# Channel sums of squares as two fp32r passes instead of one fp32 product, with four weight places and two places for squares

## The chip, the cores and the metric

The kernel runs on one NeuronCore of one Trainium2 chip. The metric is the device time of one execution in microseconds. The median of three executions before the change is 2409.48 us (2405.78 to 2413.56).

## What is computed

The input x holds 16 images of 768 channels by 32 x 32 pixels in float32. Two residual layers follow one another:

```python
# layer 0
h = transpose(group_norm(x))                       # b, h, w, c
h = gelu(layer_norm(h @ W1.T + b1, g1, beta1))     # layer norm over the 768 channels
h = gelu(layer_norm(h @ W2.T + b2, g2, beta2))
x = x + (h @ W3.T + b3)
# layer 1
se = mean_hw(group_norm(x)) @ W.T + b              # squeeze
x = x + group_norm(x) * hardsigmoid(se)            # excite
```

Group norm has 32 groups over channels and pixels. Everything is float32.

## The kernel before

**Tiling.** The 768 channels lie as 6 planes of 128 partitions, the 1024 pixels of an image as two tiles of 512. A block is three planes of one tile, 128 x 1536 elements. The images go in 8 pairs, and a pair is six jobs: roles 0 and 1 are the first product of the two images, roles 2 and 3 the second, roles 4 and 5 the third. Job n has role n % 6 in pair n // 6.

**Products.** TensorE works in fp32r, with each operand split into a high part and the rest: `a_hi` is made by ScalarE (L728), `a_lo` by VectorE (L999), and each 128-channel product is three matmuls, hi by hi (L658), lo weights by hi (L660), hi weights by lo (L661). Roles 0 to 3 are "fast" jobs. They use a seven-product scheme of block matrices: 7 steps, with sums of input blocks (`t_sum`, L1025) and of output blocks (`add`, L1034). Roles 4 and 5 are "plain", with 8 steps. A step is 27 matmuls of 128 x 512: three planes (`c`), three outputs (`o`), three terms. The bank of PSUM that a step writes must have been read by `copy_out` (L705) or `add`, which `bank_free` waits for.

**Layer norm of the fast jobs.** The weights are centred, so the mean is zero and only the sum of squares over the channels is needed. ScalarE squares the four blocks of the output into `sq` (L718), VectorE adds the planes into `sqsum`, one row per tile of 512 pixels (`square_sum`, L1047, ten instructions of 128 x 512 per job), and TensorE sums over the 128 partitions with a column of ones in `ln_sum` (L572): a true float32 product, which the trace shows as two instructions. There are 32 fast jobs with two tiles each: 64 such products. The rest of the chain is `ln_var` on ScalarE (L736), a DMA that turns the row (L435), the power -0.5 on GpSimd (L967), a DMA to DRAM (L440), and a DMA that spreads the row over the partitions into `bc` (L448), from which VectorE normalises (L1058) and ScalarE applies GELU (L744).

**Order.** Each engine's order is written out by hand, by job and step, and nothing is reordered. The layer norm of job n-1 is done in job n ("late" in the code): tile 0 is summed by TensorE in step 2 ahead of plane 2, tile 1 in step 3 ahead of plane 1 (`small_at`). All roles from 1 to 4 have such a late layer norm. In a fast job VectorE runs step 1: t_sum 2, square_sum 2, low 2 (role 1: one piece of the squeeze of an earlier image behind it); step 2: t_sum 3, square_sum 3, low 3 (role 1: the six small operations of `gate`); step 3: add 0, low 4, t_sum 4. ScalarE runs step 1: copy_out 3 of the job before, high 2, square 3; step 2: copy_out 0, high 3, ln_var 0; step 3: ln_var 1, high 4, square 0 (role 1 and 2: also `excite`, L759, which scales half an image and issues its output DMAs).

**Weights.** They are split once, kept in DRAM, and streamed through `wr`, a ring of W_SLOTS places of 1152 KB; `load_chunk` (L415) on the SyncE queue waits for the end of the step that last used the place. In a fast job step k issues the load for step k + 4. SyncE's queue is in order too, and holds the DMAs of the layer norm, the images, the residuals and the rows of the squeeze weights.

**Squares.** `sq` has one place of 128 x 1536, so `square` waits until `square_sum` has consumed the squares before:

```python
wait(act, sq_used, 4 * fasts(n) + no)
```

Of the kernel before, what the change touches and what calls it, by code (L numbers as in the profile page):

```python
# [6 lines left out]
F32 = mybir.dt.float32  # L7
# [34 lines left out]
W_SLOTS = 5  # L42
# [117 lines left out]
def program(nc, x, W1, b1, g1, beta1, W2, b2, g2, beta2, W3, b3, LW, Lb, out):  # L160
# [9 lines left out]
    with ctx:  # L170
# [17 lines left out]
        sq = sb("sq", [P, HALF, TOK])  # L188
        sqsum = sb("sqsum", [P, TILES, TOK])
        bc = sb("bc", [P, TILES, TOK])  # L190
# [58 lines left out]
        def xs_plane(t):  # L249
# [3 lines left out]
        sq_flat = sq[:].rearrange("p t n -> p (t n)")  # L253
        rows_a = [sq_flat[:, 0:C], sq_flat[:, C:2 * C], bc[:].rearrange("p a n -> p (a n)")[:, 0:C],
                  sqsum[:].rearrange("p a n -> p (a n)")[:, 0:C], sq_flat[:, 0:C], sq_flat[:, C:2 * C]]
# [51 lines left out]
        b_read = sem("b_read")  # L307
        ln_made = sem("ln_made")
# [61 lines left out]
        def _(sp):  # L370
# [88 lines left out]
            def load_lw(im, first, end):  # L459
                q = im // 2  # L460
                for r in range(first, end):
                    if im % 2 == 0:
                        if r == 0:
                            sp.wait_ge(sq_used, 4 * fasts(6 * q + 5))
                            sp.wait_ge(norm_ready, 4 * fasts(6 * q + 5))
                            sp.wait_ge(ln_made, 2 * fasts(6 * q + 5))
                        if r >= 4:
                            sp.wait_ge(z_ready, T * im + r - 3)
                    elif r == 0:
                        sp.wait_ge(xstat_ready, 24 * (q + 2))  # L470
                    elif r >= 4:
                        sp.wait_ge(z_ready, T * im + r - 3)
                    sp.dma_start(lw_row(im, r), lw_v[:, r, :]).then_inc(lw_loaded[r], 16)
# [10 lines left out]
            for n in range(JOBS):  # L484
                q, r = n // 6, role(n)
                nxt = q + 1 < PAIRS
                for k in range(1, steps(n) + 1):
                    if n == 0 and k in (5, 6):
                        store_w1(k)
# [19 lines left out]
                    if fast(n):  # L509
                        last = chunk_at(n, k) + 4  # L510
                        held = n == 1 and 4 <= k < FAST
                        for i in range(2 * FAST if n == 1 and k == FAST else last, last if held else last + 1):
                            if i == 2 * FAST + 2:
                                pieces = store_pieces(pieces, N_W2)
                            if i >= FAST:
                                load_chunk(i)
                    elif (r, k) in ((4, 1), (5, 6), (5, 7), (5, 8)) and nxt:
                        load_chunk(32 * (q + 1) + {1: 0, 6: 1, 7: 2, 8: 3}[k])
# [11 lines left out]
                    if r == 5:  # L530
                        if k == 1:
                            load_lw(2 * q, 0, 4)
                            if not nxt:
                                sp.wait_ge(op_ready, first_op(n - 1) + 4)
                                sp.dma_start(lw_all, lw_v).then_inc(end_loaded, 16)
                        if k == 4:
                            spread_means(2 * q)
                        if k == 5:
                            load_lw(2 * q, 4, 6)
# [20 lines left out]
        def _(pe):  # L560
# [8 lines left out]
            def ln_sum(n, tile):  # L569
                claim("small", ln_read, 2 * fasts(n) + tile + 1)  # L570
                pe.wait_ge(sq_used, 4 * fasts(n) + tile + 3)
                nc.tensor.matmul(small[0:1, :], ones[:, 0:1], sqsum[:, tile, :], start=True, stop=True).then_inc(ln_made, 1)  # L572
# [119 lines left out]
        def _(act):  # L692
# [15 lines left out]
            def square(n, no):  # L708

                i = (0, 3, 1, 2)[no]  # L710
                wait(act, sq_used, 4 * fasts(n) + no)
# [6 lines left out]
                nc.scalar.activation(sq[:], block(target(n), i), ACT.Square).then_inc(sq_ready, 1)  # L718

            def high(n, j):  # L720
# [7 lines left out]
                nc.scalar.activation(a_hi[:, m % OPS], operand(n, j), ACT.Copy).then_inc(hi_ready, 1)  # L728

# [51 lines left out]
            def take_half2(no):  # L781
                c, h = divmod(no, 4)
                act.wait_ge(half_ready, no + 1)
                if c == 0:
                    act.wait_ge(w1_ready, W_SLOTS)
                else:
                    act.wait_ge(piece_ready, FAST * c)
# [34 lines left out]
            def job_fast(n):  # L822
                q, r = n // 6, role(n)
                late = n > 0 and fast(n - 1)
                for k in range(1, FAST + 1):
# [3 lines left out]
                    if k == 1:  # L829
# [3 lines left out]
                        if late:  # L833
                            square(n - 1, 3)
                        if n == 0:
                            high_w1(2)
                    if k == 2:
                        copy_out(n, 0)
                        high(n, 3)
                        if late:  # L840
                            ln_var(n - 1, 0)
# [47 lines left out]
            def job_plain(n):  # L889
                q, r = n // 6, role(n)  # L890
                nxt = q + 1 < PAIRS
                for k in range(1, PLAIN + 1):
                    if k == 1:
# [3 lines left out]
                        if r == 4:  # L897
                            square(n - 1, 3)
                    if r == 4 and k in (2, 3):
                        ln_var(n - 1, k - 2)  # L900
# [94 lines left out]
        def _(dve):  # L995
# [40 lines left out]
            def square_sum(n, no):  # L1036
# [4 lines left out]
                if first:  # L1041
                    wait(dve, ln_made, 2 * fasts(n) + tile - 1)
                terms = [(sq[:, 0, :], sq[:, 1, :]), (total, sq[:, 2, :])] if first else \
                    [(total, sq[:, o, :]) for o in range(HALF)]
# [8 lines left out]
                dve.nop(nofuse=True).then_inc(sq_step, 1)  # L1053

# [227 lines left out]
            def job_fast(n):  # L1282
# [3 lines left out]
                for k in range(1, FAST + 1):  # L1286
# [13 lines left out]
                    if k == 2:  # L1300
                        t_sum(n, 3)
# [8 lines left out]
                    if k == 3:  # L1310
                        if r == 0:
                            gn_var(1, prev)
                        add(n, 0)
                        if r == 0:
# [31 lines left out]
            def job_plain(n):  # L1346
# [3 lines left out]
                for k in range(1, PLAIN + 1):  # L1350
# [11 lines left out]
                    if k == 2:  # L1362
                        if r == 4:
                            square_sum(n - 1, 3)
# [5 lines left out]
                    if k == 3:  # L1370
                        if r == 5:
# [77 lines left out]
            low(0, 0)  # L1449
            t_sum(0, 1)  # L1450
# [57 lines left out]
```

## Time and profile before

| | |
|---|---|
| median of 3 executions | 2409.48 us |
| the profiled execution, device time | 2405.86 us |
| its span, first to last instruction | 2404.1 us |
| mean granted TensorE clock | 0.982 of full |
| TensorE busy | 96% of the span |
| VectorE busy | 77% |
| ScalarE busy | 57% |
| GpSimd busy | 4% |
| DMA queues | 232 GB/s on average |

Two microseconds of the device time lie outside the span. The engine lines of the page give busy time; the records of successive matmuls overlap, so the spacing of their starts tells what one costs.

### The profile page before, as it was taken

How to read it: one execution, taken by the hardware profiler on the slowest of the kernel's cores; microseconds unless marked ns; L12 is line 12 of the kernel's file. 1: busy time of each engine (PE TensorE's matmuls, PEld its weight loads, DVE VectorE, ACT ScalarE, POOL GpSimd, SP SyncE). 2: the span in 40 equal slices, each digit the busy share in tenths (PEclk: the TensorE clock that was granted, in tenths of full speed). 3: DMA queues.
4: the chain of work that ended last, by engine and by line, in shares of the span. 5: the costliest groups of instructions: out<-in, count | busy, mean ns of one | idle time of the engine just before them, and what ended most of it. 6: DMA issues, size and time to landing. Idle time of an engine off the chain costs nothing.

```text
span 2404.1 us, 26315 instructions
## 1 busy us (share of the span) xinstructions
PE 2296.4 (96%) x9876; PEld 1825.6 (76%) x9876; DVE 1856.3 (77%) x2208; ACT 1371.7 (57%) x1480; POOL 102.3 (4%) x108
## 2 busy tenths in 40 slices
PE   5879999999999999999999999999999999999995
PEld 4767787777877778777887678777787777777784
DVE  7887778787787878786878777787678787787755
ACT  3667535764367734776356754477535773377721
POOL 0000000000000000000000000000000000000000
PEclk8989999999999999999999999999999999999997
DMA  5687757667577657765587565956757666677633
GB/s 223 241 299 238 260 185 302 225 213 265 184 263 247 245 186 273 250 245 201 193 307 251 184 233 192 344 191 201 274 190 281 231 231 228 216 269 258 204 134 118
DMA packets 175086, 557.55 MB, mean 232 GB/s; under 512 B 32496, under 2 KB 40944, under 8 KB 141680
## 3 DMA queue, kind: packets, MB, share of 16 engines
q1 hardware_dynamic: 149808, 508.65, 59.2%
q10 hardware_dynamic: 25152, 47.21, 5.6%
q8 instruction: 79, 1.29, 0.2%
q14 instruction: 47, 0.39, 0.0%
HBM read 483.94 MB, written 71.74 MB: 231 GB/s over the span
## 4 chain that ended last, share of the span: by engine, by line
PE 43%; issue 36%; DVE 10%; DMA 6%; ACT 3%; POOL 2%; SPq 0%; ACTq 0%; POOLq 0%; DVEq 0%
PE products L658 14%; PE products L660 14%; PE products L661 14%; DMA xs<-in_x 2%; DMA bc<-r_dram 2%; DVE grp L1058 2%; POOL scal L967 1%; DMA r_dram<-scal 1%; DVE a_lo L999 1%; DVE grp L1025 1%; DVE grp L1072 1%; PE small L572 1%; DVE ystat L1081 1%; ACT a_hi L728 1%; ACT grp L705 1%
## 5 line engine op out<-in xcount | busy, mean ns | idle before, releaser
L658 PE MATMUL products<-a_hi,wr 128*128 128x512 f32 x3168 | 1256.4, 397 | 41.0 <-DVE grp L1034 20.7
L660 PE MATMUL products<-a_hi,wr 128*128 128x512 f32 x3168 | 1239.4, 391 | 0.0
L661 PE MATMUL products<-a_lo,wr 128*128 128x512 f32 x3168 | 1238.3, 391 | 0.0
L658 PEld LDWEIGHTS products<-a_hi,wr 128*128 128x128 f32 x3168 | 598.5, 189 | 229.2 <-issue 103.3
L999 DVE TENSOR_TENSOR a_lo<-grp,a_hi 128x1536 fp32r<-128x1536 f32 x288 | 505.4, 1755 | 312.3 <-ACT a_hi L728 307.2
L661 PEld LDWEIGHTS products<-a_lo,wr 128*128 128x128 f32 x3168 | 598.0, 189 | 126.6
L660 PEld LDWEIGHTS products<-a_hi,wr 128*128 128x128 f32 x3168 | 598.8, 189 | 118.8
L728 ACT ACTIVATE a_hi<-grp 128x1536 fp32r<-128x1536 f32 x288 | 426.9, 1485 | 441.4 <-PE products L661 222.4
L744 ACT ACTIVATE grp<-grp,vec 128x512 f32<-128x512 f32 x384 | 284.2, 804 | 189.6 <-DVE grp L1058 189.6
L1058 DVE TENSOR_TENSOR grp<-grp,bc 128x1536 f32<-128x1536 f32 x128 | 220.9, 1752 | 71.2 <-DMA bc<-r_dram 71.1
L718 ACT ACTIVATE sq<-grp 128x1536 f32<-128x1536 f32 x128 | 190.2, 1486 | 140.3 <-DVE sqsum L1047 116.0
L705 ACT ACTIVATE grp<-products,vec 128x512 f32<-128x512 f32 x384 | 234.4, 684 | 2.2 <-DMA out<-grp 2.2
L1025 DVE TENSOR_TENSOR grp<-grp 128x1536 f32<-128x1536 f32 x128 | 224.4, 1753 | 4.1 <-DVE sqsum L1047 3.2
L1047 DVE TENSOR_TENSOR sqsum<-sqsum,sq 128x512 f32<-128x512 f32 x256 | 176.9, 691 | 19.1 <-ACT sq L718 12.4
L1034 DVE TENSOR_TENSOR grp<-products,grp 128x1536 f32<-128x1536 f32 x96 | 168.1, 1751 | 3.6 <-PE products L661 3.1
L1072 DVE SCALAR_TENSOR_TENSOR grp<-products,vec,grp 128x512 f32<-128x512 f32 x192 | 131.8, 742 | 21.8 <-PE products L661 21.8
L967 POOL TENSOR_TENSOR scal<-scal 128x4 f32<-128x4 f32 x64 | 81.5, 1273 | 1433.6 <-DMA scal<-bc 1433.6
L759 ACT ACTIVATE grp<-grp,scal 128x1024 f32<-128x1024 f32 x90 | 105.0, 1230 | 61.0 <-DVE scal L1166 59.3
L1081 DVE BATCH_NORM_STATS2 ystat<-grp 128x6 f32<-128x512 f32 x192 | 119.8, 681 | 0.0
L736 ACT ACTIVATE bc<-small,scal 1x512 f32<-1x512 f32 x64 | 43.1, 673 | 124.2 <-PE small L572 116.7
L752 ACT ACTIVATE grp<-grp,scal 128x1536 f32<-128x1536 f32 x61 | 99.0, 1672 | 10.8 <-DVE scal L1135 10.8
L1089 DVE BATCH_NORM_STATS2 xstat<-xs 128x6 f32<-128x512 f32 x84 | 53.8, 682 | 28.7 <-DMA xs<-in_x 28.7
(100 smaller groups left out, 565.7 us busy)
## 6 DMA issues: line engine op xcount, KB each, us to landing
wr<-w_dram SPq DMA_DIRECT2D x249, 1152.0 KB, 8.7
grp<-in_x SPq DMA_DIRECT2D x64, 768.0 KB, 12.9
grp<-in_x SPq DMA_DIRECT2D x32, 1536.0 KB, 13.4
out<-grp ACTq DMA_DIRECT2D x60, 768.0 KB, 7.6
xs<-in_x SPq DMA_DIRECT2D x42, 512.0 KB, 8.2
bc<-r_dram SPq DMA_DIRECT2D x64, 256.0 KB, 5.0
xs<-in_L_conv_W SPq DMA_DIRECT2D x35, 384.0 KB, 14.1
sq<-in_L_conv_W SPq DMA_DIRECT2D x32, 384.0 KB, 4.0
```

What stands on the lines that cost most here:

```text
L658: nc.tensor.matmul(acc, hi, a_hi[:, a, c, :], start=(fresh and c == 0), stop=False, skip_group_check=True)
L660: nc.tensor.matmul(acc, lo, a_hi[:, a, c, :], start=False, stop=False, skip_group_check=True)
L661: mm = nc.tensor.matmul(acc, hi, a_lo[:, a, c, :], start=False, stop=(c == HALF - 1), skip_group_check=True)
L705: nc.scalar.activation(dst[:, o, :], products[:, HALF * banks(n, k) + o, :], ACT.Identity, bias=bias[layer][:, c:c + 1], scale=1.0).then_i ...
L718: nc.scalar.activation(sq[:], block(target(n), i), ACT.Square).then_inc(sq_ready, 1)
L728: nc.scalar.activation(a_hi[:, m % OPS], operand(n, j), ACT.Copy).then_inc(hi_ready, 1)
L744: g = nc.scalar.activation(t[:, o, :], t[:, o, :], ACT.Gelu, bias=bet[layer][:, c:c + 1], scale=gam[layer][:, c:c + 1])
L999: nc.vector.tensor_tensor(a_lo[:, m % OPS], operand(n, j), a_hi[:, m % OPS].bitcast(F32), ALU.subtract) \
L1025: nc.vector.tensor_tensor(*args, ALU.subtract).then_inc(t_made, 1)
L1034: nc.vector.tensor_tensor(t, products[:, HALF * g:HALF * (g + 1), :], t, ALU.add).then_inc(add_ready, 1)
L1047: op = nc.vector.tensor_tensor(total, a, b, ALU.add)
L1058: nc.vector.tensor_tensor(t, t, bc[:, tile, :].unsqueeze(1).to_broadcast([P, HALF, TOK]), ALU.mult) \
```

## The change

`ln_sum` becomes two fp32r passes. ScalarE copies the row sum into `ss_hi` (`ln_high`), VectorE subtracts to get `ss_lo` (`ln_low`), and TensorE adds up `ones_r` by `ss_hi` and `ones_r` by `ss_lo` in one accumulation. Both tiles of a job use the same `ss_hi` and `ss_lo`. In a fast job `ln_low(0)` stands first in VectorE's step 2, and `ln_low(1)` in step 3 behind `add(n, 0)`; ScalarE has `ln_high(0)` behind square 3, and `ln_high(1)` in step 2 ahead of `ln_var(0)`. `sq` gets a second place, so `square` waits for the squares before the last. For the memory, `wr` has four places, and the load for step k + 3 is issued in step k. The splitting of W1 at the start uses the four places too. The squeeze rows 4 and 5 of the even images have places of their own, and are loaded with the other four.

```diff
-W_SLOTS = 5
+W_SLOTS = 4
+LEAD = W_SLOTS - 1
...
-        sq = sb("sq", [P, HALF, TOK])
+        sq = sb("sq", [P, 2, HALF, TOK])
         sqsum = sb("sqsum", [P, TILES, TOK])
+        ss_hi = sb("ss_hi", [P, TOK], F32R)
+        ss_lo = sb("ss_lo", [P, TOK], F32R)
+        ones_r = sb("ones_r", [P, 1], F32R)
...
-                        last = chunk_at(n, k) + 4
-                        held = n == 1 and 4 <= k < FAST
+                        last = chunk_at(n, k) + LEAD
+                        held = n == 1 and last >= 2 * FAST and k < FAST
...
-                    elif (r, k) in ((4, 1), (5, 6), (5, 7), (5, 8)) and nxt:
-                        load_chunk(32 * (q + 1) + {1: 0, 6: 1, 7: 2, 8: 3}[k])
+                    elif (r, k) == (4, 1):
+                        load_chunk(32 * q + 31)
+                    elif r == 5 and k >= 6 and nxt:
+                        load_chunk(32 * (q + 1) + k - 6)
...
-                            load_lw(2 * q, 0, 4)
+                            load_lw(2 * q, 0, 6)
...
             def ln_sum(n, tile):
                 claim("small", ln_read, 2 * fasts(n) + tile + 1)
-                pe.wait_ge(sq_used, 4 * fasts(n) + tile + 3)
-                nc.tensor.matmul(small[0:1, :], ones[:, 0:1], sqsum[:, tile, :], start=True, stop=True).then_inc(ln_made, 1)
+                pe.wait_ge(ss_high, 2 * fasts(n) + tile + 1)
+                nc.tensor.matmul(small[0:1, :], ones_r[:], ss_hi[:], start=True, stop=False)
+                pe.wait_ge(ss_low, 2 * fasts(n) + tile + 1)
+                nc.tensor.matmul(small[0:1, :], ones_r[:], ss_lo[:], start=False, stop=True).then_inc(ln_made, 1)
...
-                wait(act, sq_used, 4 * fasts(n) + no)
+                wait(act, sq_used, 4 * fasts(n) + no - 1)
...
+            def ln_high(n, tile):
+
+                act.wait_ge(sq_used, 4 * fasts(n) + tile + 3)
+                wait(act, ln_made, 2 * fasts(n) + tile)
+                nc.scalar.activation(ss_hi[:], sqsum[:, tile, :], ACT.Copy).then_inc(ss_high, 1)
...
                         if late:
                             square(n - 1, 3)
+                            ln_high(n - 1, 0)
...
                         high(n, 3)
                         if late:
+                            ln_high(n - 1, 1)
                             ln_var(n - 1, 0)
...
+            def ln_low(n, tile):
+
+                dve.wait_ge(ss_high, 2 * fasts(n) + tile + 1)
+                wait(dve, ln_made, 2 * fasts(n) + tile)
+                nc.vector.tensor_tensor(ss_lo[:], sqsum[:, tile, :], ss_hi[:].bitcast(F32), ALU.subtract) \
+                    .then_inc(ss_low, 1)
...
                     if k == 2:
+                        if late:
+                            ln_low(n - 1, 0)
                         t_sum(n, 3)
...
                         add(n, 0)
+                        if late:
+                            ln_low(n - 1, 1)
...
                     if k == 2:
                         if r == 4:
+                            ln_low(n - 1, 0)
                             square_sum(n - 1, 3)
...
-                        if r == 5:
+                        if r == 4:
+                            ln_low(n - 1, 1)
+                        else:
                             gn_var(1, im)
```

## Rows read from the trace of the kernel before

**Rows 1.** The page, part 1: busy us (share of span) of each engine.
```profile
PE 2296.4 (96%) x9876; PEld 1825.6 (76%) x9876; DVE 1856.3 (77%) x2208; ACT 1371.7 (57%) x1480; POOL 102.3 (4%) x108
```
**Rows 2.** Timeline of TensorE, job 21 (role 3), step 3: start us, duration us, instruction.
```profile
1091.78 0.39 PE L660 MATMUL products<-a_hi,wr 128*128 128x512 f32 x1
1092.00 0.39 PE L661 MATMUL products<-a_lo,wr 128*128 128x512 f32 x1
1092.32 1.02 PE L572 MATMUL small<-sqsum,ones 128*1 128x512 f32 x2
1093.27 0.50 PE L658 MATMUL products<-a_hi,wr 128*128 128x512 f32 x1
1093.61 0.40 PE L660 MATMUL products<-a_hi,wr 128*128 128x512 f32 x1
```
**Rows 3.** Groups by line and form: the channel sums.
```profile
L572 PE MATMUL small<-sqsum,ones 128*1 128x512 f32 x128 | 65.3, 591 | 0.3 <-ACT bc L736 0.3
```
**Rows 4.** Who waited, TensorE: us in total, times, longest us.
```profile
PE products L658 <- DVE grp L1034: 20.7, 15, 3.0
```
**Rows 5.** Timeline of VectorE, job 21 (role 3), steps 1 to 3.
```profile
1086.73 1.75 DVE L1025 TENSOR_TENSOR grp<-grp 128x1536 f32<-128x1536 f32 x1
1088.40 2.14 DVE L1047 TENSOR_TENSOR sqsum<-sqsum,sq 128x512 f32<-128x512 f32 x3
1090.68 1.76 DVE L999 TENSOR_TENSOR a_lo<-grp,a_hi 128x1536 fp32r<-128x1536 f32 x1
1092.36 1.75 DVE L1034 TENSOR_TENSOR grp<-products,grp 128x1536 f32<-128x1536 f32 x1
1095.46 1.76 DVE L999 TENSOR_TENSOR a_lo<-grp,a_hi 128x1536 fp32r<-128x1536 f32 x1 [1.35 <-ACT a_hi L728]
```
**Rows 6.** Timeline of ScalarE, job 21, step 3.
```profile
1093.38 0.68 ACT L736 ACTIVATE bc<-small,scal 1x512 f32<-1x512 f32 x1 [2.81 <-PE small L572]
1093.96 1.47 ACT L728 ACTIVATE a_hi<-grp 128x1536 fp32r<-128x1536 f32 x1
```
**Rows 7.** Timeline of VectorE, job 19 (role 1), steps 2 and 3.
```profile
993.26 1.75 DVE L1025 TENSOR_TENSOR grp<-grp 128x1536 f32<-128x1536 f32 x1
994.93 2.14 DVE L1047 TENSOR_TENSOR sqsum<-sqsum,sq 128x512 f32<-128x512 f32 x3
997.21 1.76 DVE L999 TENSOR_TENSOR a_lo<-grp,a_hi 128x1536 fp32r<-128x1536 f32 x1
...
999.97 1.75 DVE L1034 TENSOR_TENSOR grp<-products,grp 128x1536 f32<-128x1536 f32 x1
1001.64 1.75 DVE L999 TENSOR_TENSOR a_lo<-grp,a_hi 128x1536 fp32r<-128x1536 f32 x1
```
**Rows 8.** Timeline of ScalarE, job 19, step 3.
```profile
999.37 0.68 ACT L736 ACTIVATE bc<-small,scal 1x512 f32<-1x512 f32 x1 [2.27 <-PE small L572]
...
1003.21 3.49 ACT L759 ACTIVATE grp<-grp,scal 128x1024 f32<-128x1024 f32 x3
```
**Rows 9.** Timelines, job 33 (role 3), step 3: VectorE's add, ScalarE's ln_var 1.
```profile
1667.32 1.75 DVE L1034 TENSOR_TENSOR grp<-products,grp 128x1536 f32<-128x1536 f32 x1
...
1670.00 0.68 ACT L736 ACTIVATE bc<-small,scal 1x512 f32<-1x512 f32 x1 [4.47 <-PE small L572]
```
**Rows 10.** Timelines, job 22 (role 4), step 3: ScalarE's ln_var 1, VectorE's low 3.
```profile
1138.89 0.68 ACT L736 ACTIVATE bc<-small,scal 1x512 f32<-1x512 f32 x1 [4.57 <-PE small L572]
...
1140.98 1.76 DVE L999 TENSOR_TENSOR a_lo<-grp,a_hi 128x1536 fp32r<-128x1536 f32 x1 [8.27 <-ACT a_hi L728]
```
**Rows 11.** TensorE's timeline behind an idle stretch; engines in windows: us, busy, PEclk, DMA.
```profile
159.92 0.79 PE L658 MATMUL products<-a_hi,wr 128*128 128x512 f32 x1 [5.47 <-DMA wr<-w_dram]
...
159.90:163.70 3.80, 3.78 (x9) 3.01 (x10) 3.77 (x7) 3.18 (x7) 0.00 (x0) 0.50 0.80 315
```
**Rows 12.** DMA: a weight load at job 24, its landing, step 4 of TensorE; all loads.
```profile
1232.28 1.36 SPq L415 DMA_DIRECT2D wr<-w_dram  x2
...
DMA to landing us min/median/max: 11.7/11.7/11.7
...
1243.80 0.39 PE L658 MATMUL products<-a_hi,wr 128*128 128x512 f32 x1
...
wr<-w_dram SPq DMA_DIRECT2D x249, 1152.0 KB, 8.7
```

More of the change, by code:

```diff
@@ L250, in xs_plane @@
             return xs[:, HW * (t % 2):HW * (t % 2 + 1)]
-        sq_flat = sq[:].rearrange("p t n -> p (t n)")
+        sq_flat = sq[:].rearrange("p a t n -> p (a t n)")
         rows_a = [sq_flat[:, 0:C], sq_flat[:, C:2 * C], bc[:].rearrange("p a n -> p (a n)")[:, 0:C],
-                  sqsum[:].rearrange("p a n -> p (a n)")[:, 0:C], sq_flat[:, 0:C], sq_flat[:, C:2 * C]]
+                  sqsum[:].rearrange("p a n -> p (a n)")[:, 0:C], sq_flat[:, 2 * C:3 * C], sq_flat[:, 3 * C:4 * C]]
         rows_b = [xs[:, 0:C], xs[:, C:2 * C], xs[:, 2 * C:3 * C], rows_a[2], xs[:, 0:C], xs[:, C:2 * C]]
@@ L307, in program @@
         b_read = sem("b_read")
+        ss_high = sem("ss_high")
+        ss_low = sem("ss_low")
         ln_made = sem("ln_made")
@@ L466, in load_lw @@
                             sp.wait_ge(ln_made, 2 * fasts(6 * q + 5))
-                        if r >= 4:
-                            sp.wait_ge(z_ready, T * im + r - 3)
                     elif r == 0:
@@ L487, in _ @@
                 for k in range(1, steps(n) + 1):
-                    if n == 0 and k in (5, 6):
+                    if n == 0 and k in (4, 5, 6):
                         store_w1(k)
@@ L537, in _ @@
                             spread_means(2 * q)
-                        if k == 5:
-                            load_lw(2 * q, 4, 6)
                     if r == 0 and q > 0:
@@ L717, in square @@
                     act.wait_ge(e_ready, 12 * fasts(n) + 12)
-                nc.scalar.activation(sq[:], block(target(n), i), ACT.Square).then_inc(sq_ready, 1)
+                nc.scalar.activation(sq[:, no % 2], block(target(n), i), ACT.Square).then_inc(sq_ready, 1)
             def high(n, j):
@@ L784, in take_half2 @@
                 if c == 0:
-                    act.wait_ge(w1_ready, W_SLOTS)
+                    act.wait_ge(w1_ready, ORDER.index("S1") + 1)
                 else:
@@ L898, in job_plain @@
                             square(n - 1, 3)
+                            ln_high(n - 1, 0)
                     if r == 4 and k in (2, 3):
+                        if k == 2:
+                            ln_high(n - 1, 1)
                         ln_var(n - 1, k - 2)
@@ L1040, in square_sum @@
                 dve.wait_ge(sq_ready, 4 * fasts(n) + no + 1)
[L1041 to L1044, printed above, removed]
+                part = sq[:, no % 2]
+                terms = [(part[:, 0, :], part[:, 1, :]), (total, part[:, 2, :])] if first else \
+                    [(total, part[:, o, :]) for o in range(HALF)]
                 for s, (a, b) in enumerate(terms):
@@ L1449, in _ @@
             low(0, 0)
+            nc.vector.tensor_copy(ones_r[:], ones[:, 0:1])
             t_sum(0, 1)
```

## The prediction

> **What bounds the kernel now.** The first view is the page's engine shares: TensorE is busy for 96% of the span, VectorE for 77% [rows 1]. So time is won or lost only where TensorE's stream of matmuls gets shorter or gets a gap. The second view is TensorE's timeline. There the reader should look at the spacing of starts, not at the durations: two product matmuls start 0.22 to 0.23 us apart [rows 2], and a step of 27 takes 27 x 0.227 = 6.12 us. Around a channel sum the start of L661 at 1092.00 is followed by L658 at 1093.27 and L660 at 1093.61. Without the sum L660 would stand at 1092.00 + 2 x 0.227 = 1092.45. One channel sum therefore costs 1.16 us, and there are 64 (two instructions each) [rows 3]: 74 us of the span. The third view is the list of waits. It shows that TensorE already waits for VectorE's `add` 15 times, 20.7 us in all [rows 4]. That is the warning in this profile: in the fast jobs VectorE is nearly as late as TensorE, so the question of the change is where VectorE stands when TensorE asks for `ss_lo`. The fourth view is the timelines of VectorE and ScalarE in three kinds of job (role 1, role 3, role 4), which I walk below. Role 2 is like role 3.
>
> **What the change removes: 64 fp32 products.** Two fp32r matmuls of 512 columns in place of each cost at least 2 x 0.227 = 0.45 us [rows 2]. The trace has no fp32r matmul with one output column. Bounds are 0 us (from nothing) and 1.16 us (as dear as now), the nearest row is the product's spacing. I take that, with no extra for going in and out: 0.45 us, a saving of 0.70 us per sum where neither pass waits, 64 x 0.70 = 45 us at most. In the Trainium skill, "FP8 and Floating Point Precision" (section TensorE Precision Notes) says that a true FP32 product takes four passes through the array. The trace's 1.16 us is five spacings, not four; by the rule alone the saving would be 2 x 0.227 = 0.45 us each, 29 us in all.
>
> **What it adds.** (a) 64 `ln_low` on VectorE, 128 x 512 from SBUF. Three `square_sum` instructions of that shape take 2.14 us [rows 5]; I take 0.65 us in a row of others (0.49 to 0.72: a third of an `a_hi` copy of 1.47 us, or a third of 2.14) [rows 5, 6]. (b) 64 `ln_high` on ScalarE, 0.5 to 0.68 us [rows 6], I take 0.6. (c) The waits, and these decide.
>
> *Role 3 (job 21).* In step 1 ScalarE gains from the second place of squares, so that low 2 ends about 0.6 us sooner, and this pays for `ln_low(0)`: t_sum 3 keeps its place at 1086.73. Behind it square_sum 3, low 3 and add 0 run back to back until 1092.36 + 1.75 = 1094.11 [rows 5]. Then comes `ln_low(1)`, 1094.1 to 1094.7, and a release takes some 0.15 us, so the second pass can start at 1094.87. TensorE, 0.70 us early from tile 0, would like to start it at 1092.00 - 0.70 + 2 x 0.227 = 1091.75 [rows 2]. It stands still for 3.1 us, and all matmuls of the job are queued behind it. The next product matmul starts at 1094.87 + 0.33 = 1095.2 where it was 1093.27: +1.9 us. ScalarE's ln_var 1 and high 4, for which VectorE's low 4 was already waiting 1.35 us [rows 5, 6], come about 1.9 us later too. So the slack does not take the wait up: both chains move. What the DMA chain of tile 0 and VectorE's other waits give back I put at 0.2 us: +1.7 us. In some pairs VectorE stands earlier. Job 33's add ended at 1669.07, 0.93 us before ln_var 1, where job 21's ended 0.73 us after it [rows 5, 6, 9]. There the cost is about 1.66 us less, +0.3. I count five jobs of the first kind and three of the second: 5 x 1.7 + 3 x 0.3 = 9.4 us.
>
> *Role 2.* The same wait, +1.9 us for TensorE. But ScalarE's `excite` half stands ahead of ln_var 1 and only moves by `ln_high(1)` and what it waits for, 1.3 us. These jobs had most of the waits for `add` at step 7 [rows 4], which take up TensorE's extra: +1.3 us, 7 x 1.3 = 9 us.
>
> *Role 1 (job 19).* There is no spare place in VectorE's row here (squeeze and gate lie in it), so `ln_low(0)` pushes t_sum 3, square_sum 3, low 3 and add 0 by 0.65 us. Add 0 ends at 999.97 + 1.75 + 0.65 = 1002.4 [rows 7], `ln_low(1)` at 1003.0, the second pass starts at 1003.15 and ends at 1003.5. Ln_var 1 stood at 999.37 [rows 8]: +4.2 us. High 4, square 0, the excite half at 1003.21 and all behind it follow by 3.8 to 4.0 us (low 4 at 1001.64 left 0.2 us of slack) [rows 7, 8]. TensorE idles for 5.3 us in one piece. Where it had idled 5.47 us the granted clock was 0.50, the 1.2 GHz level, for the next nine matmuls, which then stood 0.43 us apart [rows 11]: 9 x 0.2 = 1.8 us more. Of this the two waits at the end of steps 4 and 6, 0.8 us each in this job, take 1.6 us. So +4.2 + 1.8 - 1.6 = +4.4 us: 7 x 4.4 = 31 us.
>
> *Role 4 (job 22).* VectorE has waited 8.27 us when low 3 comes, and ln_var 1 has waited for TensorE for 4.57 us [rows 10]. Both parts are there in time, both sums are 0.70 us cheaper: 8 x -1.4 = -11 us.
>
> *First pair.* Jobs 1 and 2 also split the weights. Job 1's add stands further behind, the splitting hides part of it: +4 us (0 to 8); job 2: 0.
>
> *Weights.* Every load is now issued where the load for the step after it stood, so each has one step, 6.12 us, less before its use. The median landing of 8.7 us [rows 12] fits into three steps. The tight place is the first load behind the next image in role 0: issued at 1232.28, landed after 11.7 us at 1243.98, and step 4 starts at 1243.80 [rows 12]. That is 0.2 us late, 7 times. With the shifts of pair to pair I take 3 us, from 0 to 25. The splitting of W1 in four places and the earlier squeeze rows lie beside other work, at nothing. Without that cover they would cost a landing each, some 9 us once.
>
> **Sum.** 31 + 9 + 9.4 - 11 + 4 + 3 = 45.4 us, and 5 us for the clock behind the 3.1 us gaps of roles 2 and 3 (bounds: none, or 1.8 us in each of 15, 27 us): +50 us. The profiled execution has a span of 2404.1 us and a time of 2405.9 us, 3.6 us under the median of 2409.5. So 2404 + 50 = 2454 for the span, and 2409.5 + 50 = 2459.5 us for the median.
>
> **Rivals.** (A) *The sums are ready in time*, because VectorE runs ahead more than I read: 64 x 0.70 = 45 us less, 2365 us. For it: role 4. Against it: in job 21 VectorE's row is gapless up to add 0 [rows 5]. The skill bears on it. "TensorE: Matmul & The Clock Gate" (Part 2, Step-by-step) says that only weight loads are pulled ahead and the MATMULs stay in program order; if products could pass the waiting one, A would be the outcome. The wait of [rows 4] agrees, as nothing of the next step started during it. Chance 6%. (B) *The slack of VectorE takes up the waits.* After each wait VectorE has idle places (8.27 us in role 4, 1.35 us before low 4). If in roles 2 and 3 the next job starts with VectorE earlier by what TensorE lost, every second wait vanishes: 31 + 5 - 11 + some 5 x -0.7 for the sums then free = +21 us, 2430 us, inside my range; if role 1 recovers too, within 7 us of now. Chance 10%, of it 4% for no change. (C) *The ring of four runs dry.* SyncE's queue is in order, and its layer norm DMAs stand ahead of the loads and come later. If two loads per pair land 3 us late: +42 us more, 2502 us. It decides where a landing exceeds 12 us behind a wait. Chance 9%. (D) *An fp32r pass with one column is as dear as the fp32 product.* Then roles 1 to 3 hardly change, as they wait anyway, and role 4 loses its 11 us: 2471 us. Chance 5%, inside the range. My forecast has 70%.
>
> **How the numbers follow.** Slower by over 0.3% (7 us, about what a measurement of this kernel can tell from no change): forecast, C, D and B's upper part, 0.70 + 0.09 + 0.05 + 0.06 = 0.90. Same: 0.04. Faster: 0.06. The range runs from B's 2425 to 2495, which takes in the clock's bound (+22 us) and most of the weights' (+22 us) but not both with C.
>
> **What would show it.** In the profile after, the list of waits should have TensorE's `small` waiting for VectorE's `ss_lo`, some 20 times, 2.5 to 5.5 us each, 60 to 85 us in all, and none in role 4. The channel sums should take 0.45 to 0.55 us where they don't wait. The wait of `sq` for `sqsum` on ScalarE (L718) should all but go. If `small` waits for `ss_hi` instead, my walk of ScalarE is wrong; if products wait for the weights' DMA for more than 10 us, C holds; if neither wait is there, A.

## The result, and the profile after

The changed kernel takes 2450.48 us in the median of four runs (2447.63 to 2453.87), the kernel before 2408.78 us. The ratio is 1.0169, with a 95% interval of 1.0152 to 1.0186: slower by 1.7%, some 41 us. The profiled execution has a span of 2452.1 us, 48.0 us more than before. 2459.5 us was forecast (2425 to 2495), a ratio of 1.021, and 50 us for the span.

The page's engine shares of the changed kernel, to be read against [rows 1]:

```profile
PE 2284.2 (93%) x9876; PEld 1853.6 (76%) x9876; DVE 1897.1 (77%) x2273; ACT 1406.1 (57%) x1544; POOL 105.1 (4%) x108
```

TensorE is busy for 12 us less in a span 48 us longer. VectorE has 64 subtractions more and is busy for 41 us more. The list of who waited, TensorE, in the changed kernel (us in total, times, longest us) names what came in, against [rows 4]:

```profile
PE small L578 <- DVE ss_lo L1075: 70.1, 29, 8.1
PE small L584 <- DVE scal L1131: 11.1, 9, 4.3
PE products L664 <- DVE grp L1051: 9.8, 6, 2.2
...
PE products L664 <- DMA wr<-w_dram: 7.2, 5, 5.8
...
PE small L576 <- ACT bc L748: 4.7, 14, 0.5
```

The pass over the low part waited 70 us for VectorE's subtraction, 29 times, and never in role 4. At tile 1 the wait is 3.6 us in role 1 from the second pair on, 1.4 to 2.5 us in role 2 from the second pair on, and 2.5 us in seven of the eight jobs of role 3. Five short ones (0.3 to 1.1 us) are at tile 0, four of them in role 1. The wait for `add` fell from 20.7 to 9.8 us (TensorE comes later now), and the wait for weights went from 5.5 us in one place to 7.2 us in five. The last line was in no forecast: the pass over the high part of tile 1 uses the same bank of PSUM as tile 0, and ln_var 0 had not yet read it.

Groups by line and form in the changed kernel, the four new kinds of instruction, against [rows 3]:

```profile
L1075 DVE TENSOR_TENSOR ss_lo<-sqsum,ss_hi 128x512 fp32r<-128x512 f32 x64 | 43.9, 686 | 26.4 <-ACT ss_hi L740 25.1 <-DVE xs L1254 0.2
L740 ACT ACTIVATE ss_hi<-sqsum 128x512 fp32r<-128x512 f32 x64 | 40.0, 625 | 55.6 <-PE small L578 42.7 <-DVE sqsum L1063 12.9
L578 PE MATMUL small<-ss_lo,ones_r 128*1 128x512 f32 x64 | 27.0, 422 | 70.3 <-DVE ss_lo L1075 70.1
L576 PE MATMUL small<-ss_hi,ones_r 128*1 128x512 f32 x64 | 25.3, 396 | 5.2 <-ACT bc L748 4.7 <-ACT ss_hi L740 0.5
```

The timeline of TensorE in step 3 of job 21 answers to [rows 2]:

```profile
1115.41 0.39 PE L667 MATMUL products<-a_lo,wr 128*128 128x512 f32 x1
1115.97 0.39 PE L576 MATMUL small<-ss_hi,ones_r 128*1 128x512 f32 x1 [0.17 <-ACT bc L748]
1118.90 0.39 PE L578 MATMUL small<-ss_lo,ones_r 128*1 128x512 f32 x1 [2.55 <-DVE ss_lo L1075]
1119.13 0.40 PE L664 MATMUL products<-a_hi,wr 128*128 128x512 f32 x1
```

and VectorE's in the same place to [rows 5]:

```profile
1112.54 2.14 DVE L1063 TENSOR_TENSOR sqsum<-sqsum,sq 128x512 f32<-128x512 f32 x3
1114.83 1.76 DVE L1016 TENSOR_TENSOR a_lo<-grp,a_hi 128x1536 fp32r<-128x1536 f32 x1
1116.50 1.75 DVE L1051 TENSOR_TENSOR grp<-products,grp 128x1536 f32<-128x1536 f32 x1
1118.17 0.68 DVE L1075 TENSOR_TENSOR ss_lo<-sqsum,ss_hi 128x512 fp32r<-128x512 f32 x1
```

The subtraction ends at 1118.85 and the pass starts at 1118.90. The row in front of it has no gap, and no product starts while the pass waits. From L667 to the next product it is 3.72 us, where it was 1.27 us [rows 2]. In role 1 the gap is longer, 5.2 us. Behind both kinds of gap the clock falls. The engines in a window behind the gap of job 19 and in one behind the gap of job 21 (us, busy time of PE, PEld, DVE, ACT, POOL, then PEclk, DMA share, GB/s):

```profile
1022.40:1026.00 3.60, 3.60 (x10) 2.75 (x9) 1.21 (x1) 3.29 (x3) 0.00 (x0) 0.50 0.26 93
...
1120.40:1123.30 2.90, 2.90 (x8) 2.25 (x7) 1.88 (x2) 2.36 (x2) 1.08 (x1) 0.50 0.31 102
```

The matmuls of both windows stand 0.43 us apart, at the 1.2 GHz level, as in [rows 11]; behind the gap of job 19 it is 13 of them, behind that of job 21 seven. In the whole trace 179 products start 0.41 to 0.45 us behind the one before ("at half clock" below), and 58 in the kernel before. Each loses some 0.2 us, so by this estimate 24 of the 48 us are lost not in the gaps but behind them. The mean granted clock went from 0.982 to 0.969.

Where the 48 us are, from the first product matmul of each job to that of the next, after less before, us:

| role | pair 0 | pairs 1 to 7, each | sum | forecast |
|---|---|---|---|---|
| 0 | 0.0 | 0.2, 0.2, 0.8, 1.0, 0.2, 0.2, 0.5 | +3.0 | +3 (weights) |
| 1 | 6.8 | 4.4, 3.7, 4.3, 3.3, 5.5, 3.2, 4.1 | +35.2 | +31 and +4 |
| 2 | -0.6 | -1.2, 0.4, 0.1, -0.3, -1.8, 1.9, 0.7 | -0.8 | +9 |
| 3 | 2.5 | 3.3, 2.9, 3.0, 3.3, 3.3, 0.0, 2.8 | +21.2 | +9.4 |
| 4 | -1.3 | -1.35 in all | -10.8 | -11 |
| 5 | 0.0 | 0.4, 0.2, 0.3, -0.5, 0.1, -0.3, 0.0 | +0.2 | 0 |

The forecast's 5 us for the clock in roles 2 and 3 stand in no row of this table.

### The profile page after: what moved, and what is told of

Read it like the earlier page. It is cut to its first block, busy times and chain, and to the rows that moved or that the text cites. A ratio compares the mean times of both kernels' runs of the same rounds, so it can differ in the third digit from the quotient of the medians.

```text
span 2452.1 us, 26570 instructions
## 1 busy us (share of the span) xinstructions
PE 2284.2 (93%) x9876; PEld 1853.6 (76%) x9876; DVE 1897.1 (77%) x2273; ACT 1406.1 (57%) x1544; POOL 105.1 (4%) x108
## 4 chain that ended last, share of the span: by engine, by line
PE 39%; issue 36%; DVE 12%; DMA 6%; ACT 5%; POOL 2%; SPq 0%; DVEq 0%; ACTq 0%; POOLq 0%
PE products L664 13%; PE products L666 13%; PE products L667 13%; DMA xs<-in_x 2%; DVE grp L1042 2%; DMA bc<-r_dram 2%; DVE sqsum L1063 2%; ACT grp L756 2%; DMA r_dram<-scal 1%; POOL scal L984 1%; ACT a_hi L734 1%; DVE grp L1081 1%; DVE a_lo L1016 1%; DVE grp L1095 1%; DVE ystat L1104 1%
## 5 line engine op out<-in xcount | busy, mean ns | idle before, releaser
L667 PE MATMUL products<-a_lo,wr 128*128 128x512 f32 x3168 | 1249.0, 394 | 0.0
L664 PEld LDWEIGHTS products<-a_hi,wr 128*128 128x128 f32 x3168 | 605.5, 191 | 162.0 <-issue 29.2
L667 PEld LDWEIGHTS products<-a_lo,wr 128*128 128x128 f32 x3168 | 603.8, 191 | 128.9
L666 PEld LDWEIGHTS products<-a_hi,wr 128*128 128x128 f32 x3168 | 605.1, 191 | 125.1
L1081 DVE TENSOR_TENSOR grp<-grp,bc 128x1536 f32<-128x1536 f32 x128 | 220.7, 1750 | 57.0 <-DMA bc<-r_dram 57.0
L1095 DVE SCALAR_TENSOR_TENSOR grp<-products,vec,grp 128x512 f32<-128x512 f32 x192 | 131.6, 740 | 21.2 <-PE products L667 21.2
L748 ACT ACTIVATE bc<-small,scal 1x512 f32<-1x512 f32 x64 | 42.9, 670 | 101.6 <-PE small L578 94.1
L578 PE MATMUL small<-ss_lo,ones_r 128*1 128x512 f32 x64 | 27.0, 422 | 70.3 <-DVE ss_lo L1075 70.1
```

Source lines behind the costliest of these rows:

```text
L664: nc.tensor.matmul(acc, hi, a_hi[:, a, c, :], start=(fresh and c == 0), stop=False, skip_group_check=True)
L666: nc.tensor.matmul(acc, lo, a_hi[:, a, c, :], start=False, stop=False, skip_group_check=True)
L667: mm = nc.tensor.matmul(acc, hi, a_lo[:, a, c, :], start=False, stop=(c == HALF - 1), skip_group_check=True)
L1081: nc.vector.tensor_tensor(t, t, bc[:, tile, :].unsqueeze(1).to_broadcast([P, HALF, TOK]), ALU.mult) \
```

## The experiments

The kernels ran on three chips, each beside the kernel before, whose medians there were 2411.39 us (the first four kernels), 2412.27 us (two high passes with the exchange, subtraction ahead of `add`, on GpSimd, role 4 alone) and 2413.92 us (the others). So ratios to it are compared here, and differences in us are worked out from them: 1% is 24 us.

**The ring of four alone.** From the changed kernel, `sq` back to one place, the squeeze rows 4 and 5 back to their old places and times, and the fp32 sum restored:

```diff
 W_SLOTS = 4
-        sq = sb("sq", [P, 2, HALF, TOK])
+        sq = sb("sq", [P, HALF, TOK])
...
-                nc.tensor.matmul(small[0:1, :], ones_r[:], ss_hi[:], start=True, stop=False)
-                pe.wait_ge(ss_low, 2 * fasts(n) + tile + 1)
-                nc.tensor.matmul(small[0:1, :], ones_r[:], ss_lo[:], start=False, stop=True).then_inc(ln_made, 1)
+                nc.tensor.matmul(small[0:1, :], ones[:, 0:1], sqsum[:, tile, :], start=True, stop=True).then_inc(ln_made, 1)
```

> The kernel before with the ring of four weight places alone (loads issued three steps ahead), one place for squares and the fp32 sum as before. Theory W (TensorE stands still in step 3 for the low part, which VectorE makes only behind add 0): the ring costs some 3 us, 2412 us (2407 to 2418). Rival R (the ring runs dry): most of the 42 us are here, 2435 to 2450 us, with waits of products for the weights' DMA of 20 us or more.

Measured: 2407.58 us, ratio 0.9984 (0.9968 to 1.0000). The ring costs nothing that can be measured. TensorE's wait for weights is 8.6 us in four places, its longest 7.2 us in the first pair. Theory R falls.

**Ring and two places for squares.** The same with `sq` of two places, and the squeeze rows in the places of the changed kernel.

> Ring of four and two places for squares, fp32 sum as before. Theory W: ScalarE waits less for sqsum, but TensorE's path hardly moves: within 4 us of the ring alone, 2406 to 2416 us. Rival R: as the ring alone, 2435 us or more. Rival S (the second place of squares changes ScalarE's order of readiness and delays a copy that TensorE waits for): over 2420 us where the ring alone is near 2412.

Measured: 2402.15 us, ratio 0.9962 (0.9949 to 0.9974). This is below the 2406 to 2416 us that I expected, a gain of 9 us over the kernel before. In the run with the ring alone ScalarE waited 114.4 us for `sqsum` ahead of its squares; here that wait is gone. So two of the change's three parts cost nothing, and the loss lies in the split sum: from 0.9962 to 1.0169, 50 us. This kernel, and not the kernel before, is what the split sum has to be measured by.

**The high part alone.** From the changed kernel:

```diff
-                nc.tensor.matmul(small[0:1, :], ones_r[:], ss_hi[:], start=True, stop=False)
-                pe.wait_ge(ss_low, 2 * fasts(n) + tile + 1)
-                nc.tensor.matmul(small[0:1, :], ones_r[:], ss_lo[:], start=False, stop=True).then_inc(ln_made, 1)
+                nc.tensor.matmul(small[0:1, :], ones_r[:], ss_hi[:], start=True, stop=True).then_inc(ln_made, 1)
```

and no `ln_low`. This kernel leaves the low part out of the result.

> The changed kernel with the pass of the low part and VectorE's subtraction left out, so the sum of squares is only as good as its high part. Theory W: no wait for VectorE is left, each sum costs one pass of about 0.24 us where it was 1.16 us: 64 x 0.92 = 59 us under the kernel before, plus 3 us for the ring, 2353 us (2345 to 2372). Rival R: the ring's cost stays, 2390 us or more.

Measured: 2416.16 us, ratio 1.0024 (1.0013 to 1.0036). This is a clear miss of my theory W in its plain form. TensorE has nothing to wait for at the sums, each sum is one short pass, and the kernel is still slower than before. The list of who waited, TensorE, in this run shows a part of where the gain went:

```profile
PE products L662 <- DVE grp L1049: 42.2, 21, 3.4
PE products L662 <- ACT grp L709: 15.7, 12, 3.3
```

The wait for `add` doubled from 20.7 us [rows 4], and the wait for `copy_out` rose from 4.2 to 15.7 us. By role, as in the table above, it is +16.1 us in role 1, +3.9 in role 2, +1.7 in role 3 and -14.7 in role 4. In roles 1 to 3 another chain ends nearly with TensorE's, and time taken from TensorE is given back at the next bank of PSUM. More is lost behind these waits: 147 products start at half clock, where the kernel with ring and squares has 55. That is an estimated 18 us, more than the 15 us between the two kernels, and the mean granted clock is 0.974 to 0.978 in this kernel's runs against 0.982 to 0.984.

**Two passes over the high part.** The low part is made on VectorE as in the changed kernel, and no one reads it, so the result is wrong: it leaves out the low part and counts the high part twice. A wait keeps VectorE's subtraction ahead of the next copy, as the low pass did:

```diff
-                pe.wait_ge(ss_low, 2 * fasts(n) + tile + 1)
-                nc.tensor.matmul(small[0:1, :], ones_r[:], ss_lo[:], start=False, stop=True).then_inc(ln_made, 1)
+                nc.tensor.matmul(small[0:1, :], ones_r[:], ss_hi[:], start=False, stop=True).then_inc(ln_made, 1)
...
                 wait(act, ln_made, 2 * fasts(n) + tile)
+                wait(act, ss_low, 2 * fasts(n) + tile)
                 nc.scalar.activation(ss_hi[:], sqsum[:, tile, :], ACT.Copy).then_inc(ss_high, 1)
```

> The changed kernel with both passes over the high part (the sum is twice the high part; the low part is made on VectorE as in the changed kernel, and nobody reads it), so VectorE has all its added work and TensorE does not wait for it. Theory W: the wait is the cost, not the work: 64 x 0.70 = 45 us saved, 3 us for the ring, and up to 20 us back where VectorE's add is already late for step 7: 2380 us (2366 to 2398). Rival V (64 x 0.69 us more on a VectorE that is nearly on the path is the cost, wherever the wait is): 2430 us or more.

Measured: 2428.52 us, ratio 1.0077 (1.0055 to 1.0098), outside W's band and just under V's. Against the changed kernel (1.0169) the wait for the low part is worth 22 us. The other 19 us against the kernel before are there without it (28 us against the kernel with ring and squares). Neither theory had that: W leaves too little, and V says that the wait is worth nothing.

**What the added work does, and where.** With that the open question was why roles 1 to 3 lose without any wait for the low part. I saw two ways: the work as such (0.63 us and 0.69 us per tile) lengthens a loop of ScalarE and VectorE (L), or ln_high 1 stands in front of ln_var 0 on ScalarE and holds up the DMA chain to normalise (P). The same kernel with the two exchanged, in role 4 too:

```diff
-                            ln_high(n - 1, 1)
                             ln_var(n - 1, 0)
+                            ln_high(n - 1, 1)
```

> The kernel with two high passes again (sum is twice the high part, low part made and unused), with the copy for tile 1 (ln_high 1) behind the layer norm's ln_var 0 on ScalarE instead of ahead of it. Theory P: ln_var 0 is held up by some 1.3 us behind ln_high 1 and with it the DMA chain to normalise, which in roles 1 to 3 leads to the waits for add; then this gives some 20 us back, 2405 to 2415 us. Theory L (it is the added work of 0.63 us per copy and 0.69 us per subtraction that lengthens the loop): 2422 to 2432 us, as before the move.

Measured: 2396.11 us, ratio 0.9935 (0.9920 to 0.9950). The exchange of two instructions on an engine that is busy 57% of the span is worth 1.4%, 34 us, more than P forecast. No other single move gave as much. ScalarE's timeline in job 21 with ln_high 1 (L740) in front of ln_var 0 (L748), step 3 starting at 1103.30:

```profile
1100.77 1.49 ACT L733 ACTIVATE a_hi<-grp 128x1536 fp32r<-128x1536 f32 x1 [1.11 <-DVE grp L1042]
1102.83 0.63 ACT L740 ACTIVATE ss_hi<-sqsum 128x512 fp32r<-128x512 f32 x1 [0.57 <-DVE sqsum L1063]
1103.36 0.67 ACT L748 ACTIVATE bc<-small,scal 1x512 f32<-1x512 f32 x1
```

and exchanged, step 3 starting at 1087.29:

```profile
1086.40 1.49 ACT L733 ACTIVATE a_hi<-grp 128x1536 fp32r<-128x1536 f32 x1 [1.12 <-DVE grp L1042]
1087.80 0.66 ACT L748 ACTIVATE bc<-small,scal 1x512 f32<-1x512 f32 x1
1088.45 0.64 ACT L740 ACTIVATE ss_hi<-sqsum 128x512 fp32r<-128x512 f32 x1
```

Behind `high` (L733) ln_var 0 starts 1.1 us late in the first: 0.57 us for the fourth `square_sum`, and the copy itself. In the second it follows at once. (Counted from the start of step 3 it comes at 0.06 and 0.51 us, as VectorE happens to stand earlier in the job of the first kernel; the effect has to be read over all pairs.) The start of the first normalise (L1081), counted from the start of step 2 in the mean of pairs 1 to 7, moves from 22.0 to 20.1 us in role 1, 22.4 to 21.3 in role 2 and 19.1 to 18.6 in role 3 (before the change: 19.7, 21.3, 18.2).

P named one path, and the traces show two more things that changed. The matmuls of both sums write the same bank of PSUM, so tile 1 waits until ln_var 0 has read it. This wait is in the list of the first kernel and gone in the second:

```profile
PE small L576 <- ACT bc L748: 11.2, 14, 1.9
```

In its place 4.5 us of waiting for the high part have come. TensorE's wait for `add` fell from 42.1 to 30.0 us, and the products at half clock from 98 to 48, an estimated 10 us. So the 34 us are not those of the chain to normalise alone.

**A wait and no work.** To see the delay by itself, the kernel with ring and squares (fp32 sum, 0.9962) got one wait:

```diff
+                            act.wait_ge(sq_used, 4 * fasts(n - 1) + 4)
                             ln_var(n - 1, 0)
```

> Ring of four and two places for squares with the fp32 sum, and on ScalarE one wait more and no work: ln_var 0 waits for the fourth square_sum, as it does behind ln_high 1 in the changed kernel. Theory P (a late ln_var 0 costs, since the DMA chain to normalise starts from it): 8 to 20 us more than without the wait (2402 us), so 2410 to 2422 us, with normalise later in roles 1 to 3. If the copy's 0.63 us and not the wait is what held ln_var 0 up: within 5 us of 2402 us.

Measured: 2417.51 us, ratio 1.0016 (1.0007 to 1.0025): 0.54%, 13 us more, as P said. The line that the wait made on ScalarE, and TensorE's wait for `add`, which was 19.6 us without it:

```profile
ACT bc L746 <- DVE sqsum L1059: 12.4, 22, 0.6
```
```profile
PE products L662 <- DVE grp L1045: 27.9, 17, 2.9
```

ScalarE waits 0.6 us at most in each of 22 jobs, and the kernel gets longer by the sum of it. Here TensorE's list has no wait for the bank of the sums, so P holds as a cause of its own: in roles 1 to 3 a delay of ln_var 0 comes out at the end nearly one to one. The wait holds up what stands behind ln_var 0 on ScalarE as well, and no run separates the two.

**The subtraction ahead of add 0.** From the changed kernel:

```diff
                         low(n, 3)
+                        if late:
+                            ln_low(n - 1, 1)
...
                         add(n, 0)
-                        if late:
-                            ln_low(n - 1, 1)
```

> The changed kernel with the subtraction for tile 1 moved ahead of add 0 on VectorE (to the end of step 2, ahead of the gate in role 1). Theory W (place of the subtraction): the low part comes 1.75 us sooner in roles 2 and 3 and 2.9 us sooner in role 1, so of the 70 us that the sum waits for the low part some 22 x 2 = 45 us go. Theory L, formed after the last four runs (in roles 1 to 3 the loop of ScalarE and VectorE is nearly as long as TensorE's, and the added work lengthens it by itself): the wait goes, but products wait for add 0 and the copies instead, and the time does not fall below that of the kernel with two high passes, 2428 us. W alone: 2405 us. L: 2425 to 2436 us. Rival V (VectorE's work is all): no change, 2450 us.

Measured: 2426.69 us, ratio 1.0062 (1.0046 to 1.0078), 26 us less than the changed kernel, in the band of L. TensorE's waits:

```profile
PE products L664 <- DVE grp L1051: 35.0, 22, 3.0
PE small L578 <- DVE ss_lo L1075: 19.2, 24, 0.9
```

The wait for the low part fell from 70 to 19 us, and 25 of the 51 us came back as waits for `add`. The waits left are short ones (3.0 us at most): 65 products start at half clock, where the changed kernel has 179. That is an estimated 23 us, so most of the gain is the clock's. L's reason, the added work, isn't shown by this.

**ln_var 0 first, nothing else.** The exchange on ScalarE made in the changed kernel, in roles 1 to 3.

> The changed kernel with ln_var 0 ahead of ln_high 1 on ScalarE, nothing else. Theory P: normalise and GELU come 1 to 2 us sooner, but TensorE still waits for the low part behind add 0, and that wait is longer than what is gained behind it: 2450 less 10 to 25 us, 2425 to 2440 us, with the wait for the low part at 60 to 80 us. If both costs add up freely, as the 32 us between the two kernels with two high passes suggest: 2418 us.

Measured: 2439.18 us, ratio 1.0103 (1.0090 to 1.0117), in P's band: 16 us less. The wait for the low part stays, 72.7 us in 30 places. Here the exchange is worth half of the 34 us. TensorE's own wait may hide the rest; what the trace shows is that the products at half clock stay, 178 of them.

**Both moves.**

> Both moves: ln_var 0 ahead of ln_high 1, and the subtraction for tile 1 ahead of add 0. Theories W and P together: the early subtraction gave 24 us (2451 to 2427), the order on ScalarE 32 us: 2395 to 2405 us, with a wait for the low part of some 20 to 40 us. If the early subtraction now waits for the later high part and holds up low 3 and add 0: 2410 us or more.

Measured: 2402.48 us, ratio 0.9947 (0.9933 to 0.9960), as expected. The two moves are worth 26 and 16 us alone and 53 us together, so each hides part of the other's gain. With both, the kernel is faster than the kernel before by 0.5%. But ring and squares with the fp32 sum gave 0.4% (0.9962, 0.9949 to 0.9974), and the intervals overlap: with both moves the split sum in all jobs costs nothing any more, and no gain of its own is shown. Of its waits the low part has 24.8 us in 21 places (longest 1.4 us) and `add` 22.8 us.

**Both moves, and TensorE's sum one plane later.**

```diff
-        found += [(2, 2, ("ln0", n - 1)), (3, 1, ("ln1", n - 1))]
+        found += [(2, 2, ("ln0", n - 1)), (3, 2, ("ln1", n - 1))]
```

> Both moves, and TensorE's sum of tile 1 one plane (2.04 us) later in step 3. Theory W: the wait for the low part falls under 5 us. But ln_var 1 and with it high 4, low 4 and the second half of the layer norm come up to 1 us later in roles 1 to 3: 2390 to 2402 us. If the loop of ScalarE and VectorE from high 4 on is what bounds roles 1 to 3: 2405 us or more, slower than with both moves alone.

Measured: 2404.84 us, ratio 0.9964 (0.9951 to 0.9976). The wait for the low part is gone from the list, and the time is no better. It lies just above W's band and just under that of the loop, and the intervals of this kernel and the one with both moves overlap:

```profile
PE products L664 <- DVE grp L1051: 30.9, 21, 2.7
PE products L664 <- ACT grp L711: 20.4, 14, 2.1
```

Together 51.3 us, where the kernel with both moves alone has 24.8 + 22.8 = 47.6 us for the low part and `add`. The waits have moved and not gone.

**The subtraction on GpSimd.** From the changed kernel, both `ln_low` on GpSimd in front of its two powers, VectorE has none:

```diff
-                nc.vector.tensor_tensor(ss_lo[:], sqsum[:, tile, :], ss_hi[:].bitcast(F32), ALU.subtract) \
+                nc.gpsimd.tensor_tensor(ss_lo[:], sqsum[:, tile, :], ss_hi[:].bitcast(F32), ALU.subtract) \
```

> The changed kernel with the subtraction on GpSimd, which is busy 4% of the span. VectorE's added 44 us are gone. A 128 x 512 subtraction on GpSimd has no row in these traces; I put it at 1 to 2 us. Theory W: the low part is ready some 2 us ahead of where VectorE had it, the wait falls from 70 us to 10 to 30 us, and the time to that of the kernel with the high pass alone plus the second pass, 2416 + 12 to 2416 + 25 us: 2428 to 2441 us. Theory L with VectorE as the tight engine of the loop: 2420 us or less. If GpSimd slows VectorE where both run, or its share of the layer norm chain (L984) comes later behind the subtractions: 2445 us or more.

Measured: 2438.69 us, ratio 1.0107 (1.0089 to 1.0124). It gives 15 us, in the band of W. The group of the subtraction, and TensorE's waits:

```profile
L985 POOL TENSOR_TENSOR ss_lo<-sqsum,ss_hi 128x512 fp32r<-128x512 f32 x64 | 115.2, 1800 | 1179.4 <-ACT ss_hi L740 1179.4
```
```profile
PE small L578 <- POOL ss_lo L985: 33.3, 32, 1.4
PE products L664 <- DVE grp L1060: 24.8, 21, 2.9
PE small L576 <- ACT bc L748: 13.4, 19, 1.3
```

An idle engine is no free one: 1.80 us in place of VectorE's 0.69, and nothing was changed in the order on ScalarE. GpSimd with the exchange on ScalarE wasn't tried.

**The split sum only where there is room.** The sums made in role 4 (jobs of role 3) are split, the other 48 stay fp32:

```diff
+                if role(n) != 3:
+                    pe.wait_ge(sq_used, 4 * fasts(n) + tile + 3)
+                    nc.tensor.matmul(small[0:1, :], ones[:, 0:1], sqsum[:, tile, :], start=True, stop=True).then_inc(ln_made, 1)
+                    return
```

> The sum is split only where it is summed in role 4 (eight jobs); the other 24 jobs keep the fp32 product. Ring of four and two places for squares stay. Theory L: only role 4 had room for the added work, and there each job gets 1.35 us shorter: the kernel with ring and squares alone (2402 us) less 8 x 1.35 = 11 us, 2391 us (2388 to 2396). If the gain of role 4 is given back in roles 5 and 0, 2402 us.

Measured: 2393.58 us, ratio 0.9923 (0.9907 to 0.9940). It has the lowest time of all: 0.8% under the kernel before, 2.4% under the changed one, and 0.4% (9 us) under ring and squares with the fp32 sum, with no overlap of the intervals. (Its interval does overlap that of the kernel with both moves.) Here alone a gain of the split sum itself is shown. Role 4 gives 1.34 to 1.35 us in each of the eight pairs and 10.8 us in all, roles 5 and 0 keep it (-0.1 and +2.2 us).

## Why the prediction came out as it did

**The sign and the size** came out: 2459.5 us was forecast and 2450.5 measured, 50 us and 48 us in the span. The mechanism that was named first, a low part that VectorE makes behind add 0 and that holds up all products, is in the list of waits with 70 us in 29 places; 60 to 85 us in some 20 places of 2.5 to 5.5 us was forecast, and those of role 2 were shorter. Moving the subtraction took 26 us away, and not waiting for it 22 us.

**One fp32r pass** costs 0.23 us beside products, as taken: L578 at 1118.90, the next product at 1119.13. A job of role 4 gains 1.35 us where 1.40 was forecast. So each sum costs 1.16 - 0.675 = 0.48 us now. In the Trainium skill, "FP8 and Floating Point Precision" (TensorE Precision Notes) counts four passes for true FP32; halving four passes of 0.227 us gives an estimate of 0.45 us saved a sum. The trace has 0.675 us, and that decides.

**Role 1** was taken at +4.4 us and measured +4.1 in the seven pairs (28.4 / 7). The walk holds in its steps, the fall of the clock among them: 5.2 us between product starts at the sum, 4.0 us more than before, and then 5 to 13 products at the lower level, 2.0 us in the mean where 1.8 us was forecast. The first pair was mis-sized: 6.8 us against 4, as its add stands behind the splitting of the weights (longest wait 8.1 us).

**Role 3: the term for the clock was mis-sized.** Role 3 measured +21.2 us against +9.4. Job 21 follows the walk in the gap itself: 3.72 - 1.27 = 2.45 us more there, 0.67 us less at tile 0, so +1.8 us where +1.7 was forecast. But then the products behind the gap stand 0.43 us apart, which costs 1.6 us more. The same happened in seven of the eight jobs, 11 us in all. The forecast had 5 us for roles 2 and 3 together, and none was lost in role 2 that was not lost before (26 products at half clock, before 29). Without the clock role 3 comes to some 10 us, as forecast. The count of "five jobs of the first kind and three of the second" failed too: it took VectorE's places from the trace before, where jobs 9, 33 and 39 found it early, and in the changed kernel only job 39 does. Why 9 and 33 don't is not shown.

**Role 2: what the waits for `add` take up was mis-sized.** Role 2 measured -0.8 us against +9. At the end of step 3 the seven jobs of pairs 1 to 7 are 9.1 us later in all, and at the end of the job 0.2 us earlier: the gap at the sum was waited out in full where TensorE would have waited for `add` at step 7 in any case. In jobs 8, 14, 20 and 32 VectorE also came sooner, with `add` 0 at 8.1 to 8.5 us behind the start of step 2 where it had been 9.4, as rival B had it. The misses of role 2 (-10 us) and role 3 (+12 us) cancel, and that is luck.

**The weights** were taken at 3 us with up to 25 us above; role 0 has +3.0 us, and the ring alone costs nothing that can be measured. Rival C falls.

**The order on ScalarE** was taken at nothing. The forecast priced each copy at 0.6 us and gave the DMA chain of tile 0 no more than a part in the 0.2 us that it "gives back". The runs put the place of ln_high 1, ahead of ln_var 0, at 16 us in the changed kernel and at 34 us where TensorE doesn't wait for the low part. In the changed kernel the 16 us lie within the 48, nearly all in roles 2 and 3 (7 us each in the traces), so a part of what the forecast laid on the wait alone had a second cause.

**Rival A was mispriced.** "The sums are ready in time" was to give 45 us less, 2365 us. The nearest run, two high passes with ln_var 0 first, has no wait for the low part and took 2396 us, 16 us less (0.9935). Ring and squares alone had given 9 us, and role 4 gives 11 us, so nothing was left over from roles 1 to 3. What TensorE saves there is mostly waited out at `add` and `copy_out` (30.0 and 18.2 us). Only role 4 gave its saving in full, 1.35 us in nearly every job of every kernel with the two passes. In the kernel with both moves role 3 was 6.0 us shorter as well.

**Order.** In the Trainium skill, "TensorE: Matmul & The Clock Gate" (Part 2, Step-by-step) says that MATMULs stay in program order; the four rows of step 3 above agree, as no product starts in the 3 us in front of L578.

## What to carry to other kernels

An engine busy for 96% of the span can still have a second chain right behind it: before its instructions are made cheaper, look in each stage for what waits for what at its next buffer, and make the edit where the other engines idle (8.27 us in role 4), not everywhere. When a small operation is added to an engine with slack, ask what stands behind it: a wait of 0.6 us at most in front of the start of a long DMA chain, in 22 jobs, cost 13 us, and moving one copy behind that start gave back 16 us in the changed kernel and 34 us in one where TensorE didn't wait for the low part. When an operand is split, make the last part early: moved ahead of one `add`, it gave 26 us. Price a gap in TensorE's stream with what follows it: half of this change's cost came in products at half clock behind the gaps. And when a change has several parts, measure the part by itself: two of the three gave 9 us, which the whole then hid.

## What the runs showed of the hardware that was not expected

A float32 matmul of 512 columns with one output column costs 1.16 us among fp32r products that stand 0.227 us apart, five spacings. The subtraction of 128 x 512 with an fp32r result takes 0.69 us on VectorE and 1.80 us in the mean on GpSimd (1.28 to 2.30 us). A gap of 5.2 us between product starts took the granted clock to 0.50 for the 5 to 13 products behind it (2.0 us more in the mean), and gaps of 3.4 to 4.0 us, in which TensorE was idle for 2.5 us, did so in seven jobs of role 3 (1.6 us more each). In job 38 (role 2), with the same 2.5 us, the clock stayed at its full level right behind the gap.
